# Projections of a recurrent block made chunk by chunk, most of them between the reads of the recurrence

## The diff under test

All five mixes are made first, in four buffers (the fifth mix takes the buffer of the first again). The projections and head sums become 20 "lines", one per kind and chunk: v0, k0, v1 and r0 are made ahead of the recurrence, and the other sixteen go product by product into the stream between the reads, ahead of the early keys and values. The stream begins at pair 0 instead of pair 2 and is spread over 34 pairs. VectorE waits for k and r of a chunk at the chunk's first pair. GpSimd's products for the head sums go to the units 2 to 5 of the recurrence. SyncE stores the values of chunk 0 first and the others between the repeated loads, and loads 14 instead of 22 weight pieces (512 KB each) ahead and 20 instead of 12 beside the pairs. `prepare_selection`, which waits for the constants, comes behind the shifts on VectorE. The second state buffer is one of its own instead of a mix, and one pair of late key and value buffers is placed later (PRE_SLOTS).

```diff
@@ -105,8 +105,15 @@
 FIRST_EARLY = 2 * RING
-PACED = FIRST_EARLY + 2
-LOAD_BESIDE = {3 + 2 * i: PACED + i for i in range(12)}
+PACED = 14
+LOAD_BESIDE = {p: PACED + i for i, p in enumerate((1, 2, 3, 4, 5, 6, 8, 9, 11, 12, 14, 15, 16, 17, 19, 20, 22, 23, 25, 26))}
+STORED_BEHIND = {3: 1, 9: 2, 13: 3}
+
+
+LINES = [("v", 0), ("k", 0), ("v", 1), ("r", 0), ("k", 1), ("r", 1), ("s", 0), ("v", 2), ("v", 3), ("s", 1), ("k", 2), ("r", 2),
+         ("k", 3), ("r", 3), ("g", 0), ("g", 1), ("s", 2), ("s", 3), ("g", 2), ("g", 3)]
+LINE_AT = {line: n + 1 for n, line in enumerate(LINES)}
+LINES_AHEAD = 4
...
     og = s.og
+    m += [early_sb(f"m{i}", [P, C, N]) for i in (2, 3)]
...
-    states = [sx, m[1]]
+    states = [sx, s.below_og]
...
-    inputs = {W_V: m[1], W_K: m[0], W_R: m[1], W_G: m[0], W_O: og, W_FK: ffn_k, W_FR: ffn_r, W_FV: key_sq}
+    inputs = {W_V: m[1], W_K: m[2], W_R: m[3], W_G: m[0], W_O: og, W_FK: ffn_k, W_FR: ffn_r, W_FV: key_sq}
...
-    BA = [psum[:, c // 2, (c % 2) * N:(c % 2) * N + N] for c in range(C)]
+    TD_B = [psum[:, 2 + c // 2, (c % 2) * N:(c % 2) * N + N] for c in range(C)]
     BF = [bank[i] for i in (0, 1, 6, 7)]
-    MIX_B = [[psum[:, first + c // 2, (c % 2) * N:(c % 2) * N + N] for c in range(C)] for first in (0, 4, 0, 6, 0)]
-    GATE_B = [s.K_B, s.V_B]
+    MIX_B = [[psum[:, first + c // 2, (c % 2) * N:(c % 2) * N + N] for c in range(C)] for first in (0, 4, 0, 4, 0)]
+    LINE_B = [s.K_B, s.V_B] * (LINES_AHEAD // 2) + bank[0:2] * ((len(LINES) - LINES_AHEAD) // 2)
...
-    PRODUCTS = C * (4 + 2 * len(RECUR_HEADS))
-    RECUR_PRODUCTS = [min(PRODUCTS, PRODUCTS * max(p - AHEAD, 0) // NP) for p in range(NP + READ_LAG + 1)]
+    STREAM = [(kind, c, kc) for kind, c in LINES[LINES_AHEAD:] for kc in (range(C) if kind != "s" else range(C - 1, C))]
+    LINE_PRODUCTS = len(STREAM)
+    STREAM += [("early v", 2, c) for c in range(C)]
+    STREAM += [("early " + kind, head, c) for head in RECUR_HEADS for kind in "kv" for c in range(C)]
+    RECUR_PRODUCTS = [min(len(STREAM), len(STREAM) * p // (NP + 2)) for p in range(NP + READ_LAG + 1)]
...
+
+    def store_values(sp, c):
+
+        sp.wait_ge(line_out, LINE_AT["v", c])
+        sp.dma_start(v_home[c, :, :].rearrange("(n b) t -> b n t", b=JQ), v_t[:, c, :]).then_inc(v_stored[c], 16)
...
-        for n in range(6, 12):
+        for n in range(6, PACED):
             s.load_early(sp, n)
         sp.dma_start(sel_r[:, :, :], ins.sel_r).then_inc(sel_loaded, 16)
         sp.dma_start(heads[:, :], ins.heads).then_inc(sel_loaded, 16)
-        for n in range(12, PACED):
-            s.load_early(sp, n)
-        for c in range(C):
-            sp.wait_ge(proj_out, C + c + 1)
-            sp.dma_start(v_home[c, :, :].rearrange("(n b) t -> b n t", b=JQ), v_t[:, c, :]).then_inc(v_stored[c], 16)
+        store_values(sp, 0)
+        sp.wait_ge(td_mm, C + 1)
         for p in range(NP):
             repeat_values(sp, p)
+            if p in STORED_BEHIND:
+                store_values(sp, STORED_BEHIND[p])
             if p in LOAD_BESIDE:
                 s.load_early(sp, LOAD_BESIDE[p])
         for n in range(UNITS_BEHIND):
...
+    def weigh_keys(pool, c):
+        pool.wait_ge(uk_ready, c + 1)
+        pool.wait_ge(line_out, LINE_AT["r", c])
+        nc.gpsimd.tensor_tensor(ruk[c], ruk[c], seqs(r_t, c), ALU.mult).then_inc(ruk_ready, 1)
+
+    def weigh_values(pool, c):
+        pool.wait_ge(line_out, LINE_AT["s", c])
+        nc.gpsimd.tensor_tensor(og[:, c, :], og[:, c, :], v_t[:, c, :], ALU.mult).then_inc(diag_ready, 1)
...
             nc.gpsimd.tensor_copy(inflow[u % 2][:, :, :, 0], state0[:, c, q * JQ:q * JQ + JQ, :]).then_inc(first_set, 1)
-            if u == 1:
-                pool.wait_ge(mixed, len(MIXES))
-                for k in range(C):
-                    pool.wait_ge(proj_out, 3 * C + k + 1)
-                    pool.wait_ge(uk_ready, k + 1)
-                    nc.gpsimd.tensor_tensor(ruk[k], ruk[k], seqs(r_t, k), ALU.mult).then_inc(ruk_ready, 1)
             if u == 2:
-                for k in range(C):
-                    pool.wait_ge(sums_out, k + 1)
-                    nc.gpsimd.tensor_tensor(og[:, k, :], og[:, k, :], v_t[:, k, :], ALU.mult).then_inc(diag_ready, 1)
+                weigh_keys(pool, 0)
+                weigh_keys(pool, 1)
+                weigh_values(pool, 0)
+            elif u == 3:
+                weigh_values(pool, 1)
+            elif u == 4:
+                weigh_keys(pool, 2)
+                weigh_keys(pool, 3)
+            elif u == 5:
+                weigh_values(pool, 2)
+                weigh_values(pool, 3)
...
+        def line_done(act, kind, c):
+            at = LINE_AT[kind, c]
+            act.wait_ge(line_mm, at)
+            if kind == "g":
+                act.wait_ge(diag_ready, c + 1)
+                act.wait_ge(v_stored[c], 16)
+            to = {"v": v_t, "k": k_t, "r": r_t, "s": og, "g": gate}[kind]
+            nc.scalar.activation(to[:, c, :], LINE_B[at - 1], ACT.Silu if kind == "g" else ACT.Copy).then_inc(line_out, 1)
+
+        def key_bonus(act, c):
+            act.wait_ge(line_out, LINE_AT["k", c])
+            act.wait_ge(mixed, len(MIXES))
+            nc.scalar.activation(ruk[c], seqs(k_t, c), ACT.Copy, scale=col(V_U, c)).then_inc(uk_ready, 1)
...
-        nc.scalar.activation(decay[:, :, :, 0], zeros[:, :, :], ACT.Copy).then_inc(zeroed, 1)
-        for c in range(C):
-            act.wait_ge(td_mm, 2 + c)
-            nc.scalar.activation(gate[:, c, :], BB[c], ACT.Exp, bias=col(V_DECAY, c)).then_inc(td_exp, 1)
+        line_done(act, "v", 0)
+        nc.scalar.activation(decay[:, :, :, 0], zeros[:, :, :], ACT.Copy).then_inc(decayed, 1)
+        for c in range(C):
+            act.wait_ge(td_mm, 3 + c // 2 * 2)
+            nc.scalar.activation(k_t[:, c, :], TD_B[c], ACT.Exp, bias=col(V_DECAY, c)).then_inc(td_exp, 1)
             act.wait_ge(td_exp, c + 1)
-            nc.scalar.activation(decay[:, c, :, 1:L], seqs(gate, c)[:, :, 0:L - 1], ACT.Exp, scale=-1.0
-                                 ).then_inc(proj_out, 1)
+            nc.scalar.activation(decay[:, c, :, 1:L], seqs(k_t, c)[:, :, 0:L - 1], ACT.Exp, scale=-1.0
+                                 ).then_inc(decayed, 1)
 
         s.prepare_table(act, ACT.Silu)
-        act.wait_ge(proj_out, C)
-        for n in range(1, len(MIXES) - 1):
-            f = MIXES[n]
-            dst = {MIX_K: k_t, MIX_V: v_t, MIX_R: r_t}[f]
-            for c in range(C):
-                act.wait_ge(proj_mm, C * (n - 1) + c + 1)
-                nc.scalar.activation(dst[:, c, :], BB[c], ACT.Copy).then_inc(proj_out, 1)
-                if f == MIX_K and c == C - 1:
-                    act.wait_ge(mixed, len(MIXES))
-                    act.wait_ge(proj_out, 3 * C)
-                    for k in range(C):
-                        nc.scalar.activation(ruk[k], seqs(k_t, k), ACT.Copy, scale=col(V_U, k)).then_inc(uk_ready, 1)
+        act.wait_ge(decayed, C + 1)
+        line_done(act, "k", 0)
+        line_done(act, "v", 1)
+        line_done(act, "r", 0)
+        key_bonus(act, 0)
         nc.scalar.activation(xc[:, :, :, 0], prev[:, 1, :, :], ACT.Copy).then_inc(c_prev, 1)
...
         for u in range(NU):
             c, q = divmod(u, NJ)
-            if u == 0:
-                for k in range(C):
-                    act.wait_ge(ruk_mm, k // 2 + 1)
-                    nc.scalar.activation(og[:, k, :], BA[k], ACT.Copy).then_inc(sums_out, 1)
-                gate_out(0)
-            for kind, head in recur_outs(u):
-                outs[kind](act, head)
+            for kind, at in recur_outs(u):
...
         def weigh_pair(p):
+            if p % PC == 0:
+                dve.wait_ge(line_out, LINE_AT["r", p // PC])
...
-        s.prepare_selection(dve, pair_col)
...
+        s.prepare_selection(dve, pair_col)
         s.prepare_biases(dve, v_rows, v_diff)
 
         for n, f in enumerate(MIXES):
             if n == 1:
                 dve.wait_ge(s.v_bias_lo, 1)
                 dve.wait_ge(s.sel_ready, 1)
-            elif n == 2:
+            elif n == 4:
                 dve.wait_ge(td_mm, 1)
-            elif n >= 3:
-                dve.wait_ge(proj_mm, C * (n - 2))
+            to = m[n % 4]
             for c in range(C):
                 dve.wait_ge(mix_mm[n], c // 2 + 1)
-                nc.vector.scalar_tensor_tensor(out=m[n % 2][:, c, :], in0=MIX_B[n][c], scalar=col(V_STACK + f, c),
+                nc.vector.scalar_tensor_tensor(out=to[:, c, :], in0=MIX_B[n][c], scalar=col(V_STACK + f, c),
...
-        dve.wait_ge(zeroed, 1)
-        dve.wait_ge(proj_out, 3 * C)
+        dve.wait_ge(decayed, C + 1)
         for p in range(AHEAD):
             inflow_pair(p)
         for p in range(AHEAD):
             scan_pair(p)
-        dve.wait_ge(proj_mm, 3 * C)
-        dve.wait_ge(proj_out, 4 * C)
         for p in range(AHEAD):
             weigh_pair(p)
 
...
-                    if c % 2 == 0 and n in (2, 4):
```

(192 more changed lines are left out.)

8 lines of the change are left out of this document (3 added, 5 removed).

## The program it belongs to

```python
# block 1: 512 channels, 32 heads of 16 (x: 16 sequences of 128 tokens)
xa = _ln(x, ln1_w, ln1_b)
sx = shifted(xa) - xa
xxx = tanh((xa + sx * maa_x) @ maa_w1)            # in five parts, each @ maa_w2
xk, xw, xv, xr, xg = xa + sx * (maa_stack + xxx)  # the five mixes
w = exp(-exp(time_decay + tanh(xw @ td_w1) @ td_w2))
r, k, v, g = xr @ Wr.T, xk @ Wk.T, xv @ Wv.T, silu(xg @ Wg.T)
def step(s, rkvw):
    a = k_t[..., :, None] * v_t[..., None, :]
    out = einsum('bhi,bhij->bhj', r_t, u * a + s)
    s = a + w_t[..., :, None] * s
    return (s, out)
x1 = x + group_norm(out) * g @ Wo.T
# then a feed-forward part of three 512x512 products (Wfk, Wfr, Wfv)
# block 2: two cross-attentions (16 heads of 128 each) to ctx_2048, and an MLP of 2048
```

## Where the time went without the edit

| | |
|---|---|
| time, median of 3 runs | 430.42 us |
| time of the profiled execution | 428.66 us |
| span of the slowest core (core 0) | 426.9 us |
| spans of cores 0 to 7 | 426.9, 425.9, 424.0, 425.2, 421.9, 422.0, 422.4, 422.8 us |
| busy, of the span | PE 97%, PEld 85%, DVE 69%, ACT 51%, POOL 7% |
| chain that ended last | PE 68%, DVE 17%, DMA 4%, ACT 4%, issue 4% |

### Its profile

The page is one execution under the profiler, slowest core; times in us unless marked ns, Lnnn a source line. Parts: engine busy times, 40 slices in busy tenths (PEclk is TensorE's granted clock), DMA queues, the critical chain, the costliest instruction groups (busy, mean ns, idle before and its releaser), DMA issues.

```text
span 426.9 us, 7289 instructions; the slowest of 8 cores (421.9 to 426.9 us)
## 1 busy us (share of the span) xinstructions
PE 412.7 (97%) x2714; PEld 363.0 (85%) x2714; DVE 295.7 (69%) x582; ACT 216.4 (51%) x525; POOL 31.3 (7%) x31
## 2 busy tenths in 40 slices
PE   8899999999999999999999999998999999999996
PEld 6568877776666688889899999987899999999996
DVE  1853287999999558617578676866677877589642
ACT  2425132122223526514677767774777777589631
POOL 0000045233431000000000000000000000000000
PEclk9999898999999999889999999999999999999899
DMA  7999576577848221212144335442153344615301
GB/s 199 336 322 343 185 185 190 158 204 225 224 159 224 101 80 50 68 49 96 53 132 145 120 104 183 159 153 97 49 170 129 103 145 143 207 49 196 100 2 49
DMA packets 20657, 62.80 MB, mean 147 GB/s; under 512 B 2064, under 2 KB 3216, under 8 KB 20624
## 3 DMA queue, kind: packets, MB, share of 16 engines
q1 hardware_dynamic: 19984, 61.63, 45.8%
q10 hardware_dynamic: 640, 0.72, 0.7%
HBM read 61.29 MB, written 1.05 MB: 146 GB/s over the span
## 4 chain that ended last, share of the span: by engine, by line
PE 68%; DVE 17%; DMA 4%; issue 4%; ACT 4%; POOL 1%; ACTq 0%; DVEq 0%; POOLq 0%
PE psum L1521 15%; PE psum L1470 14%; PE psum L971 12%; PE psum L1487 4%; PE psum L1506 3%; DVE r_m L838 3%; DVE r_inflow L828 3%; DVE r_sx L838 3%; PE psum L415 3%; PE psum L431 3%; DMA const<-in_const 2%; PE psum L446 2%; DMA r_v_rep<-v_home 2%; PE psum L458 2%; DVE r_m L846 2%
## 5 line engine op out<-in xcount | busy, mean ns | idle before, releaser
L339 DVE TENSOR_TENSOR w_lo<-raw,w_hi 128x1024 fp32r<-128x1024 f32 x60 | 72.6, 1221 | 6.5 <-ACT w_hi L333 3.1
L333 ACT ACTIVATE w_hi<-raw 128x1024 fp32r<-128x1024 f32 x60 | 62.2, 1054 | 0.0
L1470 PE MATMUL psum<-a_h_hi,w_hi 128*128 128x256 f32 (+1 forms) x192 | 57.9, 302 | 1.7 <-ACT a_h_hi L1308 1.3
L1521 PE MATMUL psum<-a_c_hi,w_hi 128*128 128x256 f32 x192 | 54.8, 286 | 0.9 <-DVE a_c_lo L343 0.7
L1470 PE MATMUL psum<-a_h_hi,w_lo 128*128 128x256 f32 (+1 forms) x192 | 54.4, 283 | 0.0
L1521 PE MATMUL psum<-a_c_hi,w_lo 128*128 128x256 f32 x192 | 54.1, 282 | 0.0
L1521 PE MATMUL psum<-a_c_lo,w_hi 128*128 128x256 f32 x192 | 54.1, 282 | 0.0
L1470 PE MATMUL psum<-a_h_lo,w_hi 128*128 128x256 f32 (+1 forms) x192 | 52.8, 283 | 0.0
L446 PE MATMUL psum<-r_ctx,whole 128*128 128x256 f32 x160 | 41.1, 390 | 2.0 <-ACT k L388 1.6
L458 PE MATMUL psum<-raw,r_ctx 128*128 128x256 f32 x160 | 41.0, 390 | 0.5 <-ACT r_gate L752 0.5
L1470 PEld LDWEIGHTS psum<-a_h_hi,w_hi 128*128 128x128 f32 x192 | 36.8, 192 | 3.4 <-ACT a_h_hi L1308 1.7
(11 more groups left out here) (182 smaller groups left out, 846.3 us busy)
## 6 DMA issues: line engine op xcount, KB each, us to landing
raw<-in_weights SPq DMA_DIRECT2D x78, 512.0 KB, 3.4
whole<-in_weights SPq DMA_DIRECT2D x18, 512.0 KB, 12.5
r_v_rep<-v_home SPq DMA_DIRECT2D x32, 256.0 KB
r_ctx<-in_ctx SPq DMA_DIRECT2D x1, 512.0 KB, 7.3
v_home<-r_gate SPq DMA_DIRECT2D x4, 128.0 KB
out<-x SPq DMA_DIRECT2D x2, 256.0 KB, 2.1
r_mix_td<-in_mix_td SPq DMA_DIRECT2D x1, 448.0 KB, 11.3
x<-in_x ACTq DMA_DIRECT2D x1, 256.0 KB, 4.8
```

What stands on the lines that cost most here:

```text
L333: nc.scalar.activation(w_high[slot][:, :], raw[slot][:, :], ACT.Copy).then_inc(w_hi, 1)
L339: nc.vector.tensor_tensor(w_low[slot][:, :], raw[slot][:, :], w_high[slot][:, :].bitcast(F32), ALU.subtract).then_inc(w_lo, 1)
L1470: mm = nc.tensor.matmul(dst, wp[a][:, off + c * P:off + c * P + P], src[b][:, c, 0:width], start=n == 0, stop=n == len(order) - 1)
L1521: mm = nc.tensor.matmul(out_bank(c), wp[a][:, PIECE + c * P:PIECE + c * P + P], src[b][:, :], start=first and c % 2 == 0 and i == 0, stop= ...
```

## Forecast, written ahead of the run

The prediction took TensorE to bound the stretch that changes. Its terms, -1.5 (reads) - 1.8 (clock) + 2 (new idle time) - 0.5 (selection), summed to -1.8 us, so 428.6 us, range 423.5 to 432.5.

## Measured

New time over old: 1.0241, so slower.

The changed kernel took 439.56 us (median of 4 runs, 439.12 to 440.52) against 430.56 us for the kernel before beside it, 9.0 us or 2.1% more by the two medians. The ratio estimated over the runs is 1.0241, with a 95% interval of 1.0205 to 1.0276; the experiments are compared by such ratios. The profiled execution took 439.38 us.

The account below looks back on a forecast made before the run.

Parts of the forecast that it names:

- the store took 3.7 us: Start of the recurrence: values are stored and loaded again before the first scans; the store was taken at 3.7 us.
- The first scans come late and TensorE idles about 2 us at the head sum: First head sum in the stream: first scans end at 49 us, TensorE arrives at 48 us; about 2 us new idle time.
- A VectorE with slack ends the idle time around the reads: Around the reads: VectorE with slack should end most of TensorE's idle time of 0.70 and 1.09 us, say 1.5 us.
- The moved products win 1.8 us by the clock: 36 projection products moved between reads: full clock instead of 0.86 would win 2.7 us; two thirds counted, 1.8 us.
- The 0.5 us for the moved selection: First chain: moving the selection off it gives at most 1 us, counted as 0.5 us.
- The recurrence begins about 20 us earlier and runs about 20 us longer: Recurrence: products moved between reads make it start and lengthen so; VectorE spends the early start waiting for reads.
- The strongest way to the other side: Store and repeated loads queue behind weight loads, first scans 5 us later, TensorE idles at head sum and first reads: about 433 us.

## Review

### Why the prediction was wrong

The forecast was 428.6 us, a gain of 1.8 us; the kernel took 439.56 us, 9.0 us more than before. TensorE's idle time between 40 and 120 us grew from 1.0 to 1.9 us to 10.0 to 10.6 us on the cores 0 to 3, by about as much as the time.

**The main cause was not in the sum.** The prediction let products move from ahead of the reads to between them and priced no wait for the stores of values that moved with them. The gate is written over the values, chunk by chunk, so the last gate waits for the last store of values. The change moved that store from ahead of the recurrence to behind the repeated load of pair 13. It was issued at 77.6 us among repeated loads and 512 KB weight loads on the same queue, and ScalarE could go on only at 89.5 us. Behind the gate stood the copy of an attention value, for whose bank TensorE stopped 5.9 us on the slowest core and 2.8 to 8.9 us on the other seven. With the stores of the last two chunks put behind pairs 7 and 8, and nothing else changed, this stop left all eight cores and the ratio to the kernel before fell from 1.0241 to 1.0095, which is about six tenths of the loss. The two ratios were measured on different occasions, with the kernel before at 430.56 and at 425.42 us, but their intervals lie apart. The waiting was not ScalarE's own work: its gate takes 0.38 us. The value's copy started at 89.75 us, right behind the gate, though its product had ended at 81.4 us. The Trainium skill, "Perfetto Trace Analysis", section "Tensor Engine Instruction (MATMUL, LD_WEIGHTS)", calls ScalarE, VectorE and GpSimd "strict FIFO"; the trace agrees.

**The step "the store took 3.7 us" held for the first store only.** It was SyncE's wait for the stores in the kernel before, from 46 to 50 us, where the DMA engines' share fell to 0.57 and 0.28. The first store of the changed kernel took 3.4 us too, from 36.9 to 40.3 us, while the DMA engines moved 33 GB/s. The last took 11.8 us. With six more weight pieces ahead of it the first took 10 us. Weight loads issued between 60 and 92 us of the changed kernel took about 12 us to land as well. The Trainium skill, "DMA: Bandwidth & Descriptors", section "Queues, rings and completion order", says that each DMA engine takes the descriptors of one ring in order. The two long stores agree, as each was issued behind other loads on the same queue; how many bytes still stood ahead of the last one is not measured.

**"The first scans come late and TensorE idles about 2 us at the head sum"** had the mechanism right and the size too small: 4.4 us on the slowest core, 1.6 to 7.3 us on the others. On the slowest core the first scans ended at 51.6 us, not at 49, and TensorE came at 49.1 us, not at 48. But this stop was only where the lateness showed first. With GpSimd's products made earlier it left, and the ratio was 1.0261, no better. In its place stood a stop at the second read, 2.6 us in the mean of the eight cores, and the stop behind the gate grew from 5.2 to 6.8 us in the mean.

**"A VectorE with slack ends the idle time around the reads", priced at 1.5 us, failed.** What slack there was went into waits. VectorE waited 8.0 to 15.6 us for repeated loads on the eight cores, where it had waited 0.9 to 4.5 us before. The prediction read the slack from 110 to 150 us; from 80 to 110 us of the kernel before VectorE had none:

```profile
core 0: us, PE busy (x) PEld busy (x) DVE busy (x) ACT busy (x) POOL busy (x), PEclk, DMA share, GB/s
80.00:110.00 30.00, 29.75 (x172) 21.24 (x170) 30.00 (x52) 6.85 (x17) 10.27 (x6) 1.00 0.72 202
```

With the stores and head sums earlier the ratio was still 1.0097 and TensorE's idle time 4.1 to 6.7 us. With the six weight pieces beside pairs 1 to 6 cut to a sixteenth as well, the idle time fell to 0.0 to 1.3 us; with the 20 pieces in full but none beside the first five pairs, to 0.1 to 2.8 us, as low as before. So this remainder of about 1% comes from the place of the weight loads, and neither from the values' way through memory nor from the denser stream. The times agree, 0.991 and 0.998 of the kernel before, but they are weaker evidence, since the kernel before ran at a lower clock beside these two runs and its own time had moved by 0.9%. Meanwhile the DMA engines stood nearly idle just ahead of the first pairs, because SyncE waits there for the first values. That is in the changed kernel's windows of its slowest core:

```profile
core 2: us, PE busy (x) PEld busy (x) DVE busy (x) ACT busy (x) POOL busy (x), PEclk, DMA share, GB/s
30.00:34.00 4.00, 4.00 (x18) 2.67 (x17) 3.97 (x8) 0.38 (x1) 0.33 (x2) 1.00 0.94 335
34.00:36.00 2.00, 2.00 (x11) 1.79 (x10) 1.97 (x4) 0.38 (x1) 0.00 (x0) 1.00 0.29 107
36.00:40.00 4.00, 4.00 (x19) 2.85 (x17) 0.72 (x3) 2.86 (x9) 0.00 (x0) 1.00 0.11 33
```

From 36 to 40 us they move 33 GB/s, where the kernel before moved 354 GB/s. Putting the six pieces there was no remedy: the first store then took 10 us, and the ratio stayed at 1.006.

**"The moved products win 1.8 us by the clock" cannot be seen in the result.** The early lines ran at full clock, four entries in 1.03 us, but from 70 to 78 us the same took 1.22 us at 0.81, and after the second stop eight entries took 3.75 us instead of 1.89. The mean clock of the slowest core was 0.969, against 0.973 before. Whether the change would win by the clock without its stops is open: the run with the pieces cut was 0.9% faster than the kernel before at a mean clock of 0.980 against 0.972 (cores 0 to 3), but that run also loads less and multiplies mostly zeros in some products, and no run separates these. The 0.5 us for the moved selection was not tested by itself either.

**"The recurrence begins about 20 us earlier and runs about 20 us longer"** was about half right at its start. VectorE's first inflow came at 46.6 instead of 55.6 us, the first read at 64.2 instead of 73.3 us, and the last read at 148.8 instead of 140.6 us.

**What held:** TensorE's work did not change (414.0 against 412.7 us busy), and the time goes roughly with its idle time, from a ratio of 1.0241 down to 0.998. The run with the pieces cut is faster than the kernel before by more than idle time: that fell by 0.7 us in the mean, the time by 3.9 us. The strongest way to the other side, 433 us by stores and repeated loads queued behind weight loads, was the right way, but it came at more places than the head sum and the first reads, and the loss was over three times the 2.6 us that it gave.

### What to carry to other kernels

When work moves past a store, list everything that waits for that store, buffers that share memory above all: here the last gate waited for the values because both use one buffer, and an engine that takes its work in order carried the wait to TensorE. Price a transfer at the place to which it moves, with what is queued ahead of it there, and look at whether the queue runs empty just before. If removing a stop gains nothing, look at the next hand-overs on every core for where it went: it was a symptom.

### What the runs showed of the hardware

A 128 KB store landed 3.4 us after its issue with the queue nearly empty, and 11.8 us after it behind repeated and weight loads. In that time the DMA engines were not busy throughout: their share in the 2 us windows from 78 to 86 us was 0.53 to 0.90, and then 1.10 and 0.98 up to 90 us.

TensorE's stop cost more than its length. The granted clock fell during the second stop, and the products behind it ran at half clock, 1.2 GHz, for some 4 us; the windows of that core around it:

```profile
core 2: us, PE busy (x) PEld busy (x) DVE busy (x) ACT busy (x) POOL busy (x), PEclk, DMA share, GB/s
84.00:86.00 2.00, 0.40 (x2) 0.00 (x0) 2.00 (x5) 0.00 (x0) 0.00 (x0) 0.93 0.90 222
86.00:88.00 2.00, 0.00 (x0) 0.00 (x0) 1.05 (x2) 0.00 (x0) 0.58 (x1) 0.84 1.10 297
88.00:90.00 2.00, 0.00 (x0) 0.00 (x0) 0.69 (x1) 0.53 (x2) 0.00 (x0) 0.50 0.98 261
90.00:92.00 2.00, 1.73 (x4) 1.49 (x5) 0.00 (x0) 0.77 (x3) 0.00 (x0) 0.50 0.74 195
92.00:94.00 2.00, 2.00 (x6) 1.55 (x6) 0.00 (x0) 0.00 (x0) 0.00 (x0) 0.50 0.88 225
```

The two groups of products right behind the stop took 3.75 and 0.78 us. At full clock the same take 1.89 and 0.47 us, so the clock cost (3.75 - 1.89) + (0.78 - 0.47) = 2.2 us on top of the 5.88 us. Against the last such groups ahead of the stop, which took 2.28 and 0.53 us at 0.81, it cost 1.7 us. Behind the first stop four entries took 1.91 us instead of 1.03.
